# Two-dimensional DCT with a channel mix: the turn between the two DCT passes through memory instead of TensorE, in seven of eight batches

**Profile.** One profiled execution on the slowest core, in us unless ns is written; L12 is line 12 of the kernel. 1 busy time (PEld: TensorE's weight loads), 2 busy tenths in 40 slices (PEclk: granted clock), 3 DMA queues, 4 the chain that ended last, 5 costly groups with the idle time before them and its releaser, 6 DMA issues.

```text
span 1469.2 us, 46603 instructions
## 1 busy us (share of the span) xinstructions
PE 1319.2 (90%) x21266; PEld 1015.0 (69%) x21266; DVE 1165.2 (79%) x1445; ACT 486.7 (33%) x816; POOL 347.1 (24%) x156
## 2 busy tenths in 40 slices
PE   3779999999999999986449999999999899999997
PEld 2557676767667676765437777777777677777776
DVE  7999999999999999954116787778777676787786
ACT  0125353525353534431002332333232232233322
POOL 0000000000000000010013444444443343444443
PEclk9999999999999999999768999999999999999999
DMA  6666556655566656498987999999999899999997
GB/s 256 231 228 231 215 216 234 231 220 207 224 245 223 230 210 232 182 374 324 394 276 281 396 399 419 389 414 388 397 387 391 315 381 362 387 403 408 395 417 296
DMA packets 70836, 455.86 MB, mean 310 GB/s; under 512 B 7792, under 2 KB 15088, under 8 KB 19440
## 3 DMA queue, kind: packets, MB, share of 16 engines
q1 hardware_dynamic: 48192, 310.66, 55.8%
q10 hardware_dynamic: 22448, 142.23, 23.8%
HBM read 310.78 MB, written 142.08 MB: 308 GB/s over the span
## 4 chain that ended last, share of the span: by engine, by line
PE 61%; DVE 29%; DMA 5%; issue 3%; ACT 1%; POOL 0%; SPq 0%; DVEq 0%; ACTq 0%; POOLq 0%
PE ps_o L801 32%; DVE lh L500 14%; DVE t L493 13%; PE ps_o L817 10%; PE ps_gram L626 6%; PE ps_h L788 4%; DMA sq<-spec_scr 3%; PE ps_aw L640 3%; PE ps_x L667 2%; PE ps_x L678 2%; PE ps_x L657 2%; PE ps_f L770 1%; DMA lh<-xt 1%; ACT spec L866 1%; DVE ot L588 0%
## 5 line engine op out<-in xcount | busy, mean ns | idle before, releaser
L588 DVE SCALAR_TENSOR_TENSOR ot<-ps_o,bias,hi 128x256 f32<-128x256 f32 (+1 forms) x768 | 381.0, 566 | 165.1 <-ACT hi L923 165.1
L801 PE MATMUL ps_o<-lohi,wlh 128*128 128x256 f32 x2048 | 484.4, 390 | 7.8 <-issue 4.3
L801 PEld LDWEIGHTS ps_o<-lohi,wlh 128*128 128x128 f32 x2048 | 383.9, 192 | 92.4 <-issue 40.8
L394 POOL TENSOR_TENSOR lohi<-xr 128x1024 f32<-128x1024 f32 x128 | 303.9, 2374 | 477.8 <-DVE lohi L578 477.8
L626 PEld LDWEIGHTS ps_gram<-lh 128*64 128x64 f32 x8192 | 259.9, 141 | 107.5 <-DVE lh L500 52.3
L923 ACT ACTIVATE hi<-ps_o,bias 128x256 f32<-128x256 f32 (+1 forms) x384 | 181.9, 545 | 452.1 <-PE ps_o L817 452.1
L626 PE MATMUL ps_gram<-lh 128*64 128x65 f32 x8192 | 278.1, 227 | 59.3 <-DVE lh L500 52.7
L493 DVE TENSOR_TENSOR t<-lh 128x2048 f32<-128x2048 f32 x128 | 287.2, 2284 | 11.7 <-DMA lh<-xt 10.2
L500 DVE TENSOR_TENSOR lh<-t 128x2048 f32<-128x2048 f32 x128 | 287.9, 2292 | 6.5
L364 POOL TENSOR_TENSOR rstd<-var,table 128x1 f32<-128x1 f32 x16 | 37.1, 2316 | 613.6 <-DVE var L419 613.6
L868 ACT ACTIVATE lh<-ps_x 128x512 f32<-128x512 f32 x120 | 132.2, 1101 | 128.3 <-PE ps_x L657 122.1
(11 more groups left out here) (72 smaller groups left out, 360.7 us busy)
## 6 DMA issues: line engine op xcount, KB each, us to landing
lh<-xt SPq DMA_DIRECT2D x128, 1024.0 KB, 6.8
xr<-x SPq DMA_DIRECT2D x128, 1024.0 KB, 9.2
out<-ot ACTq DMA_DIRECT2D x128, 1024.0 KB, 9.3
lh<-weights SPq DMA_DIRECT2D x16, 2048.0 KB, 17.9
f_scr<-fo ACTq DMA_DIRECT2D x15, 256.0 KB, 12.9
spec_scr<-spec SPq DMA_DIRECT2D x7, 512.0 KB, 4.7
sq<-spec_scr SPq DMA_DIRECT2D x16, 224.0 KB, 13.0
f<-f_scr ACTq DMA_DIRECT2D x12, 256.0 KB, 6.4
```

The costliest lines, as they stand in the source:

```text
L394: pool.tensor_tensor(lohi[n % LOHI][:, 1, :, :], v[:, :, 0, :], v[:, :, 1, :], ALU.subtract).then_inc(hi_ready, 1)
L588: ins = dve.scalar_tensor_tensor(ot[n % OUT][:, r, j, :], ps_o[p % PAIRS][:, at, 0, :], bias3[:, 0, b:b + 1], hi[p % 2][:, at, :], ALU.add ...
L801: ins = pe.matmul(ps_o[p % PAIRS][:, 2 * bank:2 * bank + 2, s, :], wlh3[:, b, s, :], lohi[n % LOHI][:, s, 4 * h + 2 * bank:4 * h + 2 * ban ...
```

**Old kernel.**

| | before |
|---|---|
| time, median of 3 (lowest to highest) | 1463.27 us (1460.54 to 1464.03) |
| the profiled execution's own time | 1471.05 us |
| its span | 1469.2 us |
| PE busy | 1319.2 us (90%) |
| DVE busy | 1165.2 us (79%) |
| ACT busy | 486.7 us (33%) |
| POOL busy | 347.1 us (24%) |
| DMA packets, MB | 70836, 455.86 |
| bytes a second over the span | 310 GB/s |

**Task.**

```python
# x: (8, 64, 256, 256) float32
def layer0(x):           # x1
    v = group_norm(x)    # 32 groups of 2 channels
    # Haar step along w and h, a 64x64 channel mix for each of LL, LH, HL, HH, inverse Haar
    return x + inverse_haar(mix(haar(v)))
def layer1(x1):
    v = group_norm(x1)
    X = dct1_2d(v)                                   # DCT-I along w, then along h
    low  = einsum('bixy,ioxy->boxy', X[:, :, :32, :32],  weights1)
    high = einsum('bixy,ioxy->boxy', X[:, :, -32:, :32], weights2)
    out_ft = zeros; out_ft[:, :, :32, :32] = low; out_ft[:, :, -32:, :32] = high
    return x1 + dct1_2d(out_ft)
out = layer1(layer0(x))
```

**Modification.** For batches 0 to 6 ScalarE copies the DCT along w into one of four staging tiles (in `wlh3`, which is free in this stage) and issues a store of it to a scratch tensor in memory, whose rows (one for each of the 128 partitions of `a` before) are PITCH elements apart. SyncE, after the raw loads of steps 8 and 9 of the next batch, loads the two halves of `a` from there with image rows on the partitions; each run of 64 channels is 256 B. The 16 transposing rounds of these batches and their 16 copies are gone, and the other 10 rounds stand in steps 6 to 15 of the next batch, one a step, the first and the fifth waiting for the loads. The last batch keeps the transposes. The helpers `rounds_done` and `rounds_before` count the rounds anew; a column range of one PSUM tile moves.

```diff
@@ -27,7 +27,9 @@
 
 RAW, HAT = 4, 4
 TURNS, WAVES, MIXES = 16, 8, 2
-ROUNDS = TURNS + WAVES + MIXES
+ROUNDS = WAVES + MIXES
+STAGES = 4
+PITCH = HP * C + 1024
 SQ, FO = 3, 3
 SLOT_PAIRS = SLOTS // 2
 PAIR_OF = (1, 0, 3, 2)
...
@@ -89,6 +91,7 @@
 
 def build(nc, xt, x, mix_t, biases, weights, constants, out):
     spec_scr = nc.dram_tensor("spec_scr", (QUADS, 2, C, B, 4 * MODES), F32, kind="Internal").ap()
+    a_scr = nc.dram_tensor("a_scr", (B - 1, P, PITCH), F32, kind="Internal").ap()
     f_scr = nc.dram_tensor("f_scr", (MODES, 2, B, 2, MODES, MODES), F32, kind="Internal").ap()
     with ExitStack() as ctx:
         def sem(name):
...
@@ -168,13 +171,14 @@
         duo = [lh[:, i * SLOT:(i + 1) * SLOT].rearrange("p (n w m) -> p n w m", w=2, m=2 * C) for i in range(2)]
         hat2 = [lh[:, 6 * SLOT + i * 16 * 260:6 * SLOT + (i + 1) * 16 * 260]
                 .rearrange("p (n i c) -> p n i c", i=2, c=C + 1) for i in range(2)]
+        staged = [wlh3[:, 2 * i:2 * i + 2, :, :].rearrange("p b s m -> p (b s m)") for i in range(STAGES)]
         hat = [hat2[i // 2][:, i % 2 * 16:i % 2 * 16 + 16].rearrange("p (r s) i c -> p r s i c", s=2)
                for i in range(HAT)]
         sums0 = ps_tiny[:, 0:2]
         u = ps_tiny[:, 8:8 + 2 * C]
         mu_cols = 160
         sums1 = ps_tiny[:, 180:182]
-        means = ps_gram[0][:, 256:256 + B]
+        means = ps_gram[0][:, 320:320 + B]
 
         def tab(name):
             lo, end = TABLE[name]
...
@@ -264,6 +276,12 @@
 
             return (spec[b % 2][:, :, q - TURNS - WAVES, :, :].rearrange("p q g l -> p l q g"),
                     ps_x[q % 2][:, :].rearrange("p (l q g) -> p l q g", q=QUADS, g=4))
+
+        def a_rows(b, s, i):
+
+            at = C * s + MODES * i
+            return (a[b % 2][:, at:at + MODES, :],
+                    a_scr[b, at:at + MODES, 0:HP * C].rearrange("m (r c) -> r m c", c=C))
 
         block = ctx.enter_context(nc.Block())
 
...
@@ -279,6 +297,15 @@
                 sp.dma_start(spec_scr[:, :, :, b, :].rearrange("q h c m -> (h c) q m"),
                              spec[b % 2][:, :, :, :, :].rearrange("p q a g l -> p q (a g l)")).then_inc(spec_stored, 16)
 
+            def load_turned(b, s):
+                if s == 0:
+                    for i in range(STAGES):
+                        sp.wait_ge(a_stored[i], 16 * (CHUNKS // STAGES) * (b + 1))
+                    if b >= 2:
+                        sp.wait_ge(x_done, rounds_done(b - 2, TURNS + WAVES - 1))
+                for i in range(2):
+                    sp.dma_start(*a_rows(b, s, i)).then_inc(a_in[b % 2][s], 16)
+
             def spectral_weights(slot):
                 half = 2 * PAIR_OF.index(slot // 2) + slot % 2
                 sp.dma_start(lh[:, slot * SLOT:(slot + 1) * SLOT], weights[half, :, :]).then_inc(w_in[slot], 16)
...
@@ -293,7 +320,9 @@
                 if k == 6 and b >= 2:
                     store_spectrum(b - 2)
                 load(n)
-            sp.wait_ge(x_done, ROUNDS * (B - 2) + TURNS + WAVES)
+                if k in (8, 9) and b > 0:
+                    load_turned(b - 1, k - 8)
+            sp.wait_ge(x_done, rounds_done(B - 2, TURNS + WAVES - 1))
             for slot in (2, 3):
                 spectral_weights(slot)
             sp.wait_ge(raw_read, STEPS // 2)
...
@@ -538,7 +567,9 @@
             norm_x1(B - 2)
             constant_terms(B - 2)
             gram_moments(B - 1)
-            for q in range(1, ROUNDS, 2):
+            for i in range(STAGES):
+                dve.wait_ge(a_stored[i], 16 * (CHUNKS // STAGES) * (B - 1))
+            for q in range(1, TURNS + ROUNDS, 2):
                 if q == 5:
                     variance(0, sums0, B - 1, sums0_done, var0_ready)
                 if q == 7:
...
@@ -658,7 +689,9 @@
                 return ins
 
             def along_h(b, w):
-                if w == 0:
+                if b < B - 1 and w % 4 == 0:
+                    pe.wait_ge(a_in[b % 2][w // 4], 32 * (b // 2 + 1))
+                elif w == 0:
                     taken(b, TURNS)
                 s = w // 4
                 for col in range(8):
...
@@ -681,10 +714,11 @@
                 return ins
 
             def round_(b, q):
-                if q >= 2:
+                first = TURNS if b < B - 1 else 0
+                if q >= first + 2:
                     taken(b, q - 1)
                 elif b > 0:
-                    taken(b - 1, ROUNDS - 1 + q)
+                    taken(b - 1, TURNS + ROUNDS - 1 + q - first)
                 if q < TURNS:
                     ins = turn(b, q)
                 elif q < TURNS + WAVES:
...
@@ -733,14 +767,10 @@
                 if b > 0 and k == 11:
                     moments1(b - 1)
                 gram(n)
-                if b > 0 and k < 12:
-                    round_(b - 1, 2 * k)
-                if b > 0 and k in (14, 15):
-                    round_(b - 1, 24 + k - 14)
+                if b > 0 and k >= 6:
+                    round_(b - 1, TURNS + k - 6)
                 along_w(n)
-                if b > 0 and k < 12:
-                    round_(b - 1, 2 * k + 1)
-            for q in range(ROUNDS):
+            for q in range(TURNS + ROUNDS):
                 if q == 2:
                     moments(B - 1)
                 if q == 8:
...
@@ -854,11 +884,21 @@
             def take_w(n):
                 b, k = divmod(n, CHUNKS)
                 act.wait_ge(aw_done, n + 1)
-                act.activation(a[b % 2][:, CHUNK * k:CHUNK * k + CHUNK, :].rearrange("p r c -> p (r c)"),
-                               ps_aw[n % 2][:, :], ACT.Copy).then_inc(aw_read, 1)
+                if b < B - 1:
+                    if n >= STAGES:
+                        act.wait_ge(a_stored[n % STAGES], 16 * (n // STAGES))
+                    act.activation(staged[n % STAGES], ps_aw[n % 2][:, :], ACT.Copy).then_inc(aw_read, 1)
+                    act.wait_ge(aw_read, n + 1)
+                    act.dma_start(a_scr[b, :, CHUNK * C * k:CHUNK * C * (k + 1)], staged[n % STAGES])\
+                       .then_inc(a_stored[n % STAGES], 16)
+                else:
+                    if k == 0:
+                        act.wait_ge(x_done, rounds_done(b - 2, TURNS + WAVES - 1))
+                    act.activation(a[b % 2][:, CHUNK * k:CHUNK * k + CHUNK, :].rearrange("p r c -> p (r c)"),
+                                   ps_aw[n % 2][:, :], ACT.Copy).then_inc(aw_read, 1)
 
             def take_round(b, q):
-                act.wait_ge(x_done, ROUNDS * b + q + 1)
+                act.wait_ge(x_done, rounds_done(b, q))
                 if q >= TURNS + WAVES:
                     act.wait_ge(x1_norm, b + 1)
                     if b >= 2:
...
@@ -885,15 +925,11 @@
                 b, k = divmod(n, CHUNKS)
                 if b > 0 and k == 0:
                     copy_gram(b - 1)
-                if b > 0 and k < 12:
-                    take_round(b - 1, 2 * k)
-                if b > 0 and k in (14, 15):
-                    take_round(b - 1, 24 + k - 14)
+                if b > 0 and k >= 6:
+                    take_round(b - 1, TURNS + k - 6)
                 take_w(n)
-                if b > 0 and k < 12:
-                    take_round(b - 1, 2 * k + 1)
             copy_gram(B - 1)
-            for q in range(0, ROUNDS, 2):
+            for q in range(0, TURNS + ROUNDS, 2):
                 take_round(B - 1, q)
 
             def store_modes(chunk):
```

More of the change, by code:

```diff
@@ L191, in build @@
         gram_copied = sem("gram_copied")
+        a_stored = [sem(f"a_stored{i}") for i in range(STAGES)]
+        a_in = [[sem(f"a_in{i}{s}") for s in range(2)] for i in range(2)]
         aw_done = sem("aw_done")
@@ L235, in build, with rounds_done, rounds_before @@
         stored = [sem(f"stored{i}") for i in range(OUT)]
+        def rounds_done(b, q):
+            return ROUNDS * b + q + 1 - (TURNS if b < B - 1 else 0)
+        def rounds_before(b):
+            return ROUNDS * b
         def stored_modes(chunk, second):
@@ L308, in _ @@
                 load_modes(chunk)
-            sp.wait_ge(x_done, ROUNDS * (B - 1) + TURNS + WAVES)
+            sp.wait_ge(x_done, rounds_done(B - 1, TURNS + WAVES - 1))
             for slot in (4, 5):
                 spectral_weights(slot)
-            sp.wait_ge(x_done, ROUNDS * B)
+            sp.wait_ge(x_done, rounds_done(B - 1, TURNS + ROUNDS - 1))
             load_modes(2)
@@ L388, in _ @@
             pool.wait_ge(pow1_done, B)
-            pool.wait_ge(x_done, ROUNDS * B)
+            pool.wait_ge(x_done, rounds_done(B - 1, TURNS + ROUNDS - 1))
             clear(2)
@@ L461, in constant_terms @@
                 if b < B - 1:
-                    dve.wait_ge(x_read, ROUNDS * (b + 1))
+                    dve.wait_ge(x_read, rounds_before(b + 1))
                 else:
-                    dve.wait_ge(x_read, ROUNDS * b + ROUNDS // 2)
-                    dve.wait_ge(x_read_dve, ROUNDS // 2)
```

(8 more changed lines are left out.)

**Predicted.** It took VectorE to pace the first stage, with no gain from the relieved TensorE, and added about 100 us of late image loads over seven batches to a no-loss time of 1460 us: predicted 1565 us, range 1485 to 1690.

**Outcome.** The kernel now needs 4.6% more time.

| | before | changed |
|---|---|---|
| time, median of 4 (lowest to highest) | 1463.65 us (1460.54 to 1470.42) | 1534.08 us (1529.94 to 1534.88) |
| ratio to before, 95% interval | | 1.0455 (1.0425 to 1.0484) |
| profiled span | 1469.2 us | 1531.9 us |
| start of VectorE's last sum of the first stage (L493; L522) | 622.9 us | 702.1 us |
| from there to the end of the span | 846.3 us | 829.8 us |

The kernel is 70 us slower. The two profiled executions differ by 62.7 us: the first stage is 79.2 us longer, and what follows it is 16.5 us shorter, although the change doesn't touch it.

The account below looks back on a forecast made before the run.

Parts of the forecast that it names:

- Nothing to win on TensorE: First stage: VectorE sets the pace, so removing 448 transposes and 112 ScalarE copies buys nothing or a few us.
- The form of the load: Loads of the turned data: 16384 pieces of 256 B at 19 to 29 ns each, 20 to 30 us per batch.
- its lower bound: Cost of a 256 B piece with bytes at the big loads' rate and the rest unchanged: 19 ns of an engine.
- The place in the queue: Image loads' queue: load 9 comes 3 to 9 us late, loads 10 and 11 cost another 5 to 11 us.
- The DMA total: First stage, per batch: DMA work becomes 75 to 85 us, at or over VectorE's 73 us.
- 63 to 140 us for seven; I take 100: First stage: delay from late image loads, 9 to 20 us per batch over seven batches, taken as 100 us.
- its cheaper bound: The low end of a 256 B piece's cost in the loads of turned data: 19 ns of an engine.
- What it left out: After the first stage: it said only that the tail stays, as the last batch keeps its TensorE turn.

**Why the prediction was right in direction, and which term was mis-sized.**

The main cause of the measured loss: the turned data come back in pieces of 256 B, 4 MB a batch, in SyncE's queue between the image loads, at about 240 GB/s where 8 KB pieces reach 420, and VectorE, which sets the pace of the first stage, waits twice a batch, 5.8 us on average, for the image loads behind them. Its idle time ahead of the first sum rose from 11.7 to 92.6 us, and the stage by 79.2 us.

- *Nothing to win on TensorE.* The prediction said that VectorE paces the stage and that 448 transposes and 112 copies are off the path. With the turn left out altogether, no transposes and no DMA, VectorE's last sum of the stage started at 619.2 us against 622.9. Right.
- *The form of the load.* It put a 256 B piece at 19 to 29 ns of an engine. Full engines moved 235 to 244 GB/s during the burst, 14.7 to 15.3 GB/s for each of 16, or 16.8 to 17.4 ns for 256 B: just below its lower bound, which at the image loads' rate in its own rows (223 GB/s at a share of 0.60) comes out at 18 ns and not 19. The same bytes in pieces of 8 KB, with the turn left out, took the kernel to 1464.17 us, 70 us less than the 1534.08 of the change. The Trainium skill, page DMA: Bandwidth & Descriptors, section Why small descriptors are slow, gives 11 cycles in place of 8 for a 256 B descriptor, 27% of overhead, and 32 bytes of metadata beside it; the direction agrees, but the rate here fell by 42 to 44% (235 to 244 of 420 GB/s).
- *The place in the queue.* It had load 9 late by 3 to 9 us and loads 10 and 11 by 5 to 11. The waits were 5.3 us for load 9 and 6.3 us for loads 10 and 11 on average, 11.6 a batch and not 14, the middle of what it had. (Its two ranges add up to 8 to 20 us, not to the 9 to 20 it stated.) With the four loads of a batch behind four image loads and not two, the time fell to 1502.00 us, so the place makes some 32 us, and even there 50 us of waits remained.
- *The DMA total.* It said 75 to 85 us a batch against VectorE's 73. Measured: a share of 0.86 over a batch of 90 us, 77 us, where a batch of the kernel before takes 78 us. With loads for two of seven batches only, the five others had no waits: the 2 KB stores alone cost nothing that shows.
- *The term that was mis-sized:* "63 to 140 us for seven; I take 100". It was 79 us, because a piece costs what its cheaper bound said, not the middle, and both waits lie in the lower half of their ranges.
- *What it left out:* the rest of the kernel isn't untouched. It is 16.5 us shorter in the changed kernel, 30.1 in the third stage less 13.6 before it. That isn't a merit of the turn: 448 transposes fewer move all later TensorE instructions, and with them the places where TensorE stops for its next instructions (15 stops, 19.4 us, in the third stage of the kernel before; none in the changed one). The kernel before, with 32 idle matmuls put at its start, shows the same: third stage 655.3 us and not 685.2, 1451.54 us in all. With 64 of them the stage took 681.1 us, and with the scratch tensor alone 682.8.

So of the 31 us between 1534 and 1565, 21 are the smaller wait and 17 a shift that nobody meant, less some 8 by which the profiled executions differ less (62.7) than the medians (70.4). Against the kernel before with its instructions shifted by half a period (1451.54 us), the change costs 83 us and not 70.

What stays open: how much of the 50 us would go if the small pieces were spread over all 16 steps, or issued from another engine's queue; neither was tried. Whether it is the 256 B of a piece or the 36 KB from one to the next that makes them slow; the run in large pieces changed both. And why the stretch between the stages is longer when the third is shorter.

**What to carry to other kernels.**

Before a turn is moved from an engine to memory, ask which engine paces that stage and how long the contiguous runs of the load are: here the relieved engine was off the path, and 256 B runs cost almost twice their bytes in DMA time, in the queue that feeds the engine that was on it. Loads that aren't urgent don't belong in one block ahead of loads that the pacing engine needs 14 us later. When two kernels differ in a stage that the change didn't touch, look for stops of the engine with the long instruction stream before crediting the change; here 32 idle matmuls at the start were worth 1%.

**What the runs showed of the hardware.**

- TensorE's stops repeat with the instruction stream. In the records a matmul of this type is two weight loads and two matmuls: 64 idle matmuls at the start are 256 records, 32 are 128. With 64 the stops of the third stage stayed at their places, with 32 all of them went. The instruction queue moved 167 packets for 2.74 MB, 16.4 KB each, and TensorE has 21266 matmuls and 21266 weight loads, so an instruction is about 64 bytes and a packet 256 of them. The Trainium skill, page Runtime: NRT & Kernel Launch, section Instruction fetch mechanics, says that instructions are refilled in blocks of 16 KiB, 256 instructions, and that crossing a border is mostly hidden. The block agrees with the shifts. Hidden it was not: 15 stops of 0.4 to 3.9 us, where a border falls behind the 128 small matmuls and the DMA share is near 1.00, and with what follows them 30 us.
- The refill stands in the trace. All 15 stops end at the same place in a block of 256 instructions, and a packet of the instruction queue ends 1.2 to 1.5 us before each of these ends. With the stream shifted by half a block, the packets came within 2.7 us ahead of that place at six of 60 blocks of the stage, where it had been 28, and no stop of over 0.35 us was left. Why a packet leaves late behind the small matmuls is not shown.
- A stop can cost more than its length. In the stop that ends at 1143.92 us TensorE was idle for 3.91 us, and from 1144 to 1147 us its granted clock was 0.50, the level of 1.2 GHz; the next 16 matmuls of the channel mix (L801) took 6.29 us where 3.72 is their time at full clock. This happened at three of the 15 stops, 13.7 us at the lower level in all. An estimate from that: up to 7 us of the 30, beside the 19.4 us of the stops themselves.

```profile
1144.00:1147.00 3.00, 3.00 (x10) 2.32 (x11) 0.00 (x0) 1.08 (x2) 1.45 (x1) 0.50 0.89 309
```
- Issuing is not free for many pieces: one load in 8 KB pieces took SyncE 0.43 us to issue, one in 256 B pieces 0.68 to 7.57 us, and the image loads behind them up to 6.2 us (7.1 when spread).
- The records don't show 256 B pieces as packets of their own: SyncE's queue counts 77312 packets where it counted 48192 before, 29120 more for 29.4 MB of loads, 1.0 KB each. The rate of the burst was nonetheless little over half.
